# Where a list of filler work is cut between the steps of an LSTM

### Which function is being tuned?

```python
x = _layernorm(x + _L0_gnn_ref(x, adj, ...))   # diffusion: h + dt * f, 8 times
x = _layernorm(x + _L1_gnn_ref(x, adj, ...))   # below
x = _layernorm(x + _L2_gnn_ref(x, adj, ...))   # aggregate, W1, batch norm, relu, W2, batch norm
x = _layernorm(x + _L3_gnn_ref(x, ..., adj, ...))

# _L1_gnn_ref
h = jax.nn.relu(jnp.einsum('ts,bsh->bth', adj, x @ Wg0 + bg0))
h = jax.nn.relu(jnp.einsum('ts,bsh->bth', adj, h @ Wg1 + bg1))
for p in range(1, MAX_SKIP + 1):
    wins = h[:, :nw * p, :].reshape(Bv * nw, p, Hd)
    last = _lstm_last(Wih[p - 1], Whh[p - 1], bih[p - 1], bhh[p - 1], wins)
    h = h.at[:, jnp.arange(nw) * p + (p - 1), :].set(last.reshape(Bv, nw, Hd))
```

### Which lines change?

Before, the filling was cut wherever the units passed a step's goal, and items without TensorE work that came next stayed with the step. Now the list of possible cuts holds only the places right behind an item with TensorE work. Among them the step takes the one for which the distance to the goal in units plus a penalty is smallest. The penalty is 0 where the next TensorE item follows from the one before (`y` then `b`, `b` then `t`, `t` then `s`, `c` then `v`, `v` then `c` of layer 1) and at both ends of the list, and `NEAR` = 150 units elsewhere. Items without TensorE work that stand at a cut go to the next part, at a step's end behind `L` with its gates. The place of the last cut may be taken again.

```diff
--- before.py
+++ after.py
@@ -836,6 +836,25 @@
                 return 88 if item[3] == 0 else 68
             return WORK.get(item[0], 0)
 
+        def follows(a, b):
+
+            if a is None:
+                return False
+            pair_ = a[0], b[0]
+            return pair_ in (("y", "b"), ("b", "t"), ("t", "s"), ("c", "v")) or pair_ == ("v", "c") and b[3] == 1
+
+        def cuts(filling):
+
+            places, spent, last, after = [(0, 0, 0)], 0, None, 0
+            for n, item in enumerate(filling):
+                if work_of(item):
+                    if last:
+                        places.append((after, spent, 0 if follows(last, item) else NEAR))
+                    last, after = item, n + 1
+                    spent += work_of(item)
+            return places + [(len(filling), spent, 0)]
+
+        NEAR = 150
         FILL = {(1, True): 450, (2, True): 700, (2, False): 360, (3, True): 660, (3, False): 430, (4, True): 520,
                 (4, False): 350}
         EVACUATED = ("xt", "b", "t", "s", "v", "r", "at", "wt", "w")
@@ -845,20 +864,19 @@
             filling = flat(stages(q_ + 1)) if q_ < NQ - 1 else flat(batch_norm())
             if q_ == NQ - 2:
                 filling = flat(with_adjacency(stages(q_ + 1)))
-            at_, spent, goal = 0, 0, 0
+            places = cuts(filling)
+            at_, goal = 0, 0
             scale_ = sum(map(work_of, filling)) / sum(FILL[p_, t_ == 0] for p_, t_, _ in steps)
             for k_ in range(NS):
                 p_, t_, _ = steps[k_]
                 halves = []
                 for part_ in (0.5, 1.0) if t_ else (1.0, 1.0):
                     upto = goal + FILL[p_, t_ == 0] * scale_ * part_
-                    now = []
-                    while at_ < len(filling) and (spent + work_of(filling[at_]) / 2 <= upto or work_of(filling[at_]) == 0
-                                                  or k_ == NS - 1 and part_ == 1.0):
-                        spent += work_of(filling[at_])
-                        now.append(filling[at_])
-                        at_ += 1
-                    halves.append(now)
+                    to_ = min((place for place in places if place[0] >= at_), key=lambda place: abs(place[1] - upto) + place[2])[0]
+                    if k_ == NS - 1 and part_ == 1.0:
+                        to_ = len(filling)
+                    halves.append(filling[at_:to_])
+                    at_ = to_
                 goal += FILL[p_, t_ == 0] * scale_
                 before = [("C", q_, k_ - 1)] if k_ else [("C", q_ - 1, NS - 1)] if q_ else []
                 before += [("H", q_, k_ + 1)] if k_ < NS - 1 else [("H", q_ + 1, 0)] if q_ < NQ - 1 else []
```

### What does the profiler show before the change?

One profiled execution on the slowest core, in us unless ns is written; L12 is line 12 of the kernel. 1 busy time (PEld: TensorE's weight loads), 2 busy tenths in 40 slices (PEclk: granted clock), 3 DMA queues, 4 the chain that ended last, 5 costly groups with the idle time before them and its releaser, 6 DMA issues. The chain is left out here.

```text
span 1035.6 us, 14415 instructions
## 1 busy us (share of the span) xinstructions
PE 932.7 (90%) x5120; PEld 798.0 (77%) x5120; DVE 676.9 (65%) x1662; ACT 540.0 (52%) x1112; POOL 308.2 (30%) x284
## 2 busy tenths in 40 slices
PE   6999998899999989999999999799989987578984
PEld 5689986789987779998779889798778863366763
DVE  7665445345656646666655765488887876779887
ACT  2042414654536554553556454457667647465644
POOL 3011312232313133232323332223433220145743
PEclk9999999999999999999999999999999998899987
DMA  8030011001010100101010010301010000000014
GB/s 218 1 80 22 21 42 61 1 21 41 1 42 1 41 21 1 41 2 41 1 41 21 1 41 1 120 1 41 22 41 21 1 1 0 1 0 1 1 42 122
DMA packets 33994, 31.62 MB, mean 31 GB/s; under 512 B 8450, under 2 KB 28034, under 8 KB 33924
## 3 DMA queue, kind: packets, MB, share of 16 engines
q1 hardware_dynamic: 32900, 30.64, 9.6%
q10 hardware_dynamic: 960, 0.07, 0.1%
q0 software_dynamic: 64, 0.00, 0.0%
HBM read 22.83 MB, written 7.87 MB: 30 GB/s over the span
## 5 line engine op out<-in xcount | busy, mean ns | idle before, releaser
L1304 ACT ACTIVATE gates<-psum,gbias 128x256 f32<-128x256 f32 (+2 forms) x312 | 158.3, 565 | 56.3 <-PE psum L67 52.7
L65 PE MATMUL psum<-LS,WI 128*128 128x256 f32 (+2 forms) x312 | 105.6, 338 | 13.9 <-ACT gates L1304 10.1
L72 POOL TENSOR_TENSOR LS<-A,LS 128x512 fp32r<-128x512 f32 (+2 forms) x44 | 48.7, 1106 | 202.1 <-ACT LS L1289 202.1
L67 PE MATMUL psum<-LS,WI 128*128 128x256 f32 (+2 forms) x312 | 104.2, 334 | 0.0
L66 PE MATMUL psum<-LS,WI 128*128 128x256 f32 (+2 forms) x312 | 104.2, 334 | 0.0
L72 POOL TENSOR_TENSOR LS<-Hodd,LS 128x512 fp32r<-128x512 f32 (+2 forms) x44 | 48.7, 1107 | 160.3 <-ACT LS L1289 160.3
L65 PEld LDWEIGHTS psum<-LS,WI 128*128 128x128 f32 x312 | 60.4, 194 | 25.5 <-POOL LS L72 10.3
L72 DVE TENSOR_TENSOR yl<-psum,yh 128x512 fp32r<-128x512 f32 x58 | 39.7, 689 | 54.8 <-ACT yh L1246 38.8
L1311 ACT ACTIVATE tc<-cell 128x512 f32<-128x512 f32 (+2 forms) x88 | 45.3, 514 | 55.7 <-DVE cell L1599 39.9
L65 PE MATMUL psum<-B2h,LT2h 128*128 128x256 f32 x256 | 72.8, 284 | 1.1 <-DVE X L1417 1.0
L67 PE MATMUL psum<-B2h,LT2l 128*128 128x256 f32 x256 | 72.4, 283 | 0.0
(11 more groups left out here) (372 smaller groups left out, 2686.1 us busy)
## 6 DMA issues: line engine op xcount, KB each, us to landing
WI<-lstm_weights SPq DMA_DIRECT2D x14, 512.0 KB, 3.6
WH<-lstm_weights SPq DMA_DIRECT2D x11, 512.0 KB, 4.6
X<-in_x SPq DMA_DIRECT2D x16, 256.0 KB
out<-X SPq DMA_DIRECT2D x16, 256.0 KB, 2.3
lstm_weights<-WI SPq DMA_DIRECT2D x4, 512.0 KB, 2.6
lstm_weights<-WH SPq DMA_DIRECT2D x3, 512.0 KB, 2.7
A<-in_adj SPq DMA_DIRECT2D x4, 256.0 KB, 4.2
z_A<-in_adj SPq DMA_DIRECT2D x1, 1024.0 KB, 5.4
```

Of the source, the lines that this page charges most:

```text
L65: pe.matmul(out, lhs[0], rhs[0], start=start, stop=False)
L67: return pe.matmul(out, lhs[1], rhs[0], start=False, stop=stop)
L72: return eng.tensor_tensor(out, full, high.bitcast(F32), ALU.subtract)
L1304: act.activation(gates[:, gate, 0:n], sh.psum[:, gate, 0:n], ACT.Tanh if gate == G else ACT.Sigmoid, bias=gbias[:, p_ - 1, gate:gate + 1]) ...
```

### What were the times without the change?

| what | value |
|---|---|
| median of 3 runs | 1039.49 us (1035.35 to 1040.06) |
| profiled execution, its own time | 1037.67 us |
| its span | 1035.6 us |
| TensorE matmul busy | 932.7 us, 90% |
| TensorE weight load busy | 798.0 us, 77% |
| VectorE busy | 676.9 us, 65% |
| ScalarE busy | 540.0 us, 52% |
| GpSimd busy | 308.2 us, 30% |
| mean granted TensorE clock | 0.966 |

### What was predicted before the run?

The prediction took TensorE to bound the middle of the kernel, with only its idle time able to change. 12 us saved less 6 is 6 us off 1039.5: 1033.5 us, 8 times in 10 between 1024 and 1042 us.

### What happened to the run time?

New time over old: 0.9744, so faster.

The kernel after takes 1011.33 us (median of 4 runs, 1010.48 to 1015.05) against 1039.4 us before. The ratio is 0.9744, with a 95% interval from 0.9724 to 0.9764: 2.6% faster, some 27 us by the ratio and 28.1 us between the medians. The profiled executions have spans of 1035.6 and 1013.0 us, which differ by only 22.6 us: the profiled one is the slowest of the four of the kernel after, with a mean granted clock of 0.969 where the other three have 0.974 to 0.976.

What follows compares the result with a forecast made beforehand.

Steps and rivals of the forecast that it cites:

- What bounds the kernel: Middle of the kernel, 120 to 750 us: TensorE busy about 591 of 630 us, so only its idle time can change.
- Price of a border: First three fills: about five moved cuts each, at 0.7 to 1.5 us, save some 4 us per fill, 12 in all.
- Empty half-steps: First three fills: about three per fill make input products wait for gate activations, costing 2 us per fill, 6 in all.
- Items behind the gates: Items without TensorE work moving behind the gates: counted as nothing.
- The last fill: Last fill, whose items have no such borders: plus or minus 1 us.

### Why was the prediction wrong?

The main cause of the measured gain of 28 us (1039.4 to 1011.3) is that LSTM matmuls now stand at borders of the filling where the next item needs the last one's evacuated result, where TensorE stood idle before. The largest part of it are six borders where the diffusion's combining products (`b`) follow the products whose results they read (`y`): TensorE had waited 12.0 us there. With only these six cuts moved, on top of the placement of the other engines' items, the time fell from 1032.9 to 1018.0 us; the other borders brought it to 1011.3 us. The gain also needed the second part of the change: with the new cuts alone the kernel took 1032.7 us.

- **What bounds the kernel.** I argued that only TensorE's idle time in the fills can change. The place was right: the three fills became 27.7 us shorter. "Only its idle time" was wrong. Idle time gave 16.8 us; TensorE's busy time for the same matmuls fell as well, by 10.8 us, and in the profiled executions six stretches of 3.4 us at half clock became one. All six followed waits of 2.06 to 3.22 us: when such waits of the kernel before were filled with 81 useless matmuls, five of the six stretches vanished and the kernel took 1035.4 instead of 1039.5 us. That term was missing from the sum. The count of stretches makes it some 7.5 us in the fills. By the mean granted clock of the timed runs (a median of 0.975 against 0.966) the kernel after has some 20 us less at half clock in its whole span, which makes some 9 us, an estimate too; filling the waits alone showed about 4 us.
- **Price of a border.** Of the borders that get LSTM work between them I counted about five in each fill, at 0.7 to 1.5 us each, and took 4 us per fill and 12 us in all, the low end, from three waits in one part of one fill. The six `y`/`b` waits alone were 1.41 to 3.19 us, 12.0 us together, and removing them was worth 14.9 us; with the other borders it was 21.5 us (1032.9 to 1011.3 us). The whole-span line of `yl` (16.6 us in 12 waits) had said this, as only 2.8 us of it (waits of 2.03 and 0.73 us) lay in the prologue, and one line of the page before has the 12.0 us in front of `b`. At the `v`/mix borders, which I counted in too, the change saved no idle time: the waits for `B2l` rose from 8.3 to 9.7 us in the three fills.
- **Empty half-steps.** The cut rule may take one place twice, so some half-steps get no filling. I charged 2 us per fill, 6 in all, for gate waits behind them. The count was right: nine input products of the three fills follow a state product at once. The price was not: only four gate waits of 0.44 to 0.86 us are left, the gate waits of the three fills fell from 7.0 to 2.4 us, and with empty half-steps forbidden the kernel took 1013.5 us, no better than the 1011.3 us of the change. So 6 us were taken off for which the runs show nothing.
- **Items behind the gates.** I counted the move of items without TensorE work as nothing. Alone it brought 6.6 us (1032.9 us). Part of that is 3.8 us of ScalarE work that no longer stands in front of gates for which TensorE had waited 3.22 us; the idle time of the fills fell by 2.4 us in all, and three stretches at half clock fewer in the profiled execution would make most of the rest. With the new cuts the move decides what an empty half-step costs: with the items in front of the gates, TensorE waited 18.6 us for gates in the three fills and forbidding empty half-steps was worth 12.7 us (1032.7 to 1020.1 us); with the items behind the gates it was worth nothing. My charge was too low for the kernel with the new cuts alone and too high for the whole change. I priced the two parts apart, and they are worth 6.8 and 6.6 us apart and 28 us together.
- **The last fill.** I gave it plus or minus 1 us. In the profiled executions 3.7 us were lost between the last graph's `v` product of layer 0 in the third fill and the last LSTM input product, with 10.2 us at half clock instead of 3.4; 1.0 us of it is the new wait for `B2l` and belongs to the third fill. The kernel without empty half-steps has the same list there and that wait too, but 3.4 us at half clock, and was 1.7 us longer than before. So about 2 us of the loss is the clock of one execution, and what is left for the last fill is some 0.7 us.

### What carries over to other kernels?

Where a static list interleaves two chains on an in-order engine, cut the filler where its next item needs the last one, and let nothing stand in front of the release that the other chain's next instruction waits for: either alone moved this kernel by 0.5%, both by 2.6%. Price such a change from all waits at the borders it moves, listed by item over the whole stage, and not from a few seen in one part of it. Two edits that meet at the same wait cannot be priced one by one.

### What did the runs show of the hardware?

Waits of only 2.1 to 3.2 us, in fills that are some 94% busy, were in six of seven cases followed by 3.4 us at half clock in the profiled execution of before, which began at most 1.5 us behind the wait's end; in the kernel with the items moved and the old cuts it was three of six. Over the three fills of all eight profiled executions 24 of 38 waits of 1.79 to 3.22 us had such a stretch at their end (it began between 0.7 us before and 1.5 us behind it), and no wait of 1.63 us or less had one. In such a stretch matmuls of 256 columns started 0.21 us apart instead of 0.12, so it cost about 1.5 us. Useless matmuls in the waits removed five of six stretches in the profiled execution and made the kernel faster by 0.1 to 0.5%.
